# Queries and keys made with channels on partitions in a decoder layer: scores on row groups of 32, values of two pairs together

### What does this kernel compute?

```python
qkv = x @ W_qkv
q, k, v = jnp.split(qkv, 3, axis=-1)
bq = to_bhwnd(q) * dh ** (-0.5)                 # windows of 128 tokens
bk = look_around(to_bhwnd(k), 1, 0, -1.0, axis=2)   # the window and the one before
...
bq = bq * jnp.cos(q_freqs) + rotate_half(bq) * jnp.sin(q_freqs)
bk = bk * jnp.cos(freqs) + rotate_half(bk) * jnp.sin(freqs)
sim = jnp.einsum('bhwid,bhwjd->bhwij', bq, bk)
sim = jnp.where(mask, mask_value, sim)
attn = jax.nn.softmax(sim, axis=-1)
out = jnp.einsum('bhwij,bhwjd->bhwid', attn, bv)
out = out.transpose(...).reshape(b, n, h * dh)
return out @ W_out
```

### What was edited?

The columns of the q and k weights are reordered on the host, so that a unit of q or k covers four heads: first the first halves (32 channels) of the four heads, then their second halves. The unit is computed with these channels on partitions and all 256 tokens as columns: twelve matmuls of 256 columns, in two halves of a bank, in place of six of 512. The rotation then works between the two halves of the bank, and its table has channels on partitions. The transposes of a pair, their copies and the tile `qk_t` are gone. Scores are made for four heads in one step, on four row groups of 32, with two accumulated products (one for each half of the channels), into four banks. In the list, scores and mask of two pairs stand together, and so do the values of two pairs; the steps of the gated attention and some of the cross-attention are put at other places. While the weights are set up, part of them is staged in another tile.

```diff
-UNITS = [("q", 0, 0), ("k", 0, 0), ("q", 1, 0), ("k", 1, 0), ("v", 0, 0), ("v", 1, 0),
-         ("q", 0, 1), ("k", 0, 1), ("q", 1, 1), ("k", 1, 1), ("v", 0, 1), ("v", 1, 1)]
-UNIT_STEPS = [-5, -5, -4, -3, -3, -2, -1, -1, 0, 1, 1, 2]
+UNITS = [("q", 0, 0), ("k", 0, 0), ("v", 0, 0), ("q", 1, 0), ("v", 1, 0), ("k", 1, 0),
+         ("q", 2, 0), ("k", 2, 0), ("v", 0, 1), ("q", 3, 0), ("v", 1, 1), ("k", 3, 0)]
+UNIT_STEPS = [-3, -2, -2, -1, -1, 0, 1, 2, 2, 3, 3, 4]
...
-        put(t - 6, 9.0, "xT", b)
+        put(t - 4, 9.0, "xT", b)
...
+        for g in range(GROUPS):
+            put(t + 2 * g, 2.0, "scores", b, g)
+            put(t + 2 * g, 3.0, "mask", b, 2 * g)
+            put(t + 2 * g, 3.1, "mask", b, 2 * g + 1)
+            put(t + 2 * g, 3.5, "exp", b, 2 * g)
+            put(t + 2 * g, 5.0, "norm", b, 2 * g)
+            put(t + 2 * g, 7.2, "exp", b, 2 * g + 1)
+            put(t + 2 * g, 8.0, "norm", b, 2 * g + 1)
         for p in range(PAIRS):
-            put(t + p - 1, 8.0, "pair", b, p)
-            put(t + p, 2.0, "scores", b, p)
-            put(t + p, 3.0, "mask", b, p)
-            put(t + p, 3.5, "exp", b, p)
-            put(t + p, 5.0, "norm", b, p)
-            put(t + p + 1, 0.0, "turn", b, p)
-            put(t + p + 1, 6.0, "values", b, p)
-            put(t + p + 2, 1.5, "y", b, p)
+            g2 = t + p - p % 2
+            put(g2 + 1, 8.2 if p % 2 else 3.0, "turn", b, p)
+            put(g2 + 2, 4.9, "values", b, p)
+            put(g2 + 3, 1.5, "y", b, p)
...
-            put(t + 24 + 2 * i, 7.5, "m_values", b, i)
-            put(t + 25 + 2 * i, 0.7, "m_back", b, i)
+            put(t + 25 + 2 * i, 4.95, "m_values", b, i)
+            put(t + 26 + 2 * i, 0.7, "m_back", b, i)
         for h in range(HALVES):
-            put(t + 20 + h, 2.1, "m_scores", b, h)
-            put(t + 23 + h, 2.2, "m_again", b, h)
-            put(t + 23 + h, 3.2, "m_exp", b, h)
-            put(t + 20 + h, 3.3, "m_max", b, h)
+            put(t + 20 + h, 5.0, "m_scores", b, h)
+            put(t + 23 + h, 5.1, "m_again", b, h)
+            put(t + 23 + h, 5.2, "m_exp", b, h)
+            put(t + 20 + h, 5.3, "m_max", b, h)
...
@block.tensor, "unit"
+                        if UNITS[i] in TURNS:
+                            base = TURNS.index(UNITS[i]) * N
+                            for half in range(2):
+                                at = base + half * P
+                                for j, (mine, w) in enumerate(SPLIT_PRODUCTS):
+                                    for k in range(KC):
+                                        ins = nc.tensor.matmul(bank[:, half * N:(half + 1) * N],
+                                                               (wqkv_high, wqkv_low)[w][:, k, at:at + P],
+                                                               (x_t_high, x_t_low)[mine][:, k, :],
+                                                               start=(j == 0 and k == 0), stop=(j == 2 and k == KC - 1))
+                            ins.then_inc(ring.filled(*step), 1)
+                            continue
...
-                    elif name == "pair":
-                        pe.wait_ge(rot_done, b * len(TURNS) + 4 * (i // 4 + 1))
-                        bank = ring.take(pe, *step)
-                        for j in range(2):
-                            for t in range(T):
-                                ins = nc.tensor.transpose(bank[:, j * N + t * P:j * N + (t + 1) * P],
-                                                          qk_rot[:, t, j * E1 + i * P:j * E1 + (i + 1) * P], ident[:, :])
-                        ins.then_inc(ring.filled(*step), 1)
                     elif name == "scores":
-                        pe.wait_ge(pair_done, b * PAIRS + i + 1)
-                        bank = [ring.take(pe, "scores", b, 2 * i + e) for e in range(2)]
-                        q, k = ([qk_t[D1 * e:D1 * (e + 1), i % 2, j, :] for e in range(2)] for j in range(2))
-                        for e in range(2):
-                            nc.tensor.matmul(bank[e][:, 0:P], q[e][:, 0:P], k[e][:, 0:P], start=True, stop=True)
-                        for e in range(2):
-                            nc.tensor.matmul(bank[e][:, P:3 * P], q[e][:, P:2 * P], k[e], start=True, stop=True)\
-                                .then_inc(ring.filled("scores", b, 2 * i + e), 1)
+                        pe.wait_ge(rot_done, b * len(TURNS) + 2 * i + 2)
+                        bank = [ring.take(pe, "scores", b, 4 * i + j) for j in range(4)]
+                        slot = (b * GROUPS + i) % ROT_SLOTS
+                        quarter = [slice(D1 // 2 * j, D1 // 2 * (j + 1)) for j in range(4)]
+                        for t, (lo, hi) in enumerate(((0, P), (P, 3 * P))):
+                            for half in range(2):
+                                for j in range(4):
+                                    ins = nc.tensor.matmul(bank[j][:, lo:hi],
+                                                           qk_rot[quarter[j], slot, 0, half, t * P:(t + 1) * P],
+                                                           qk_rot[quarter[j], slot, 1, half, 0:(t + 1) * P],
+                                                           start=(half == 0), stop=(half == 1),
+                                                           tile_position=(D1 // 2 * j, 0))
+                                    if t == T - 1 and half == 1:
+                                        ins.then_inc(ring.filled("scores", b, 4 * i + j), 1)
...
@block.scalar
-                    elif name == "pair":
-                        ...
-                        copy(qk_t[:, i % 2, :, :].rearrange("p i n -> p (i n)"), step, pair_done)
...
@block.vector, "unit" of q or k
-                        nc.vector.tensor_tensor(dst[0], bank, cos, ALU.mult)
-                        nc.vector.tensor_tensor(dst[1], bank[:, :, ::-1, :], sin, ALU.mult).then_inc(halves_done, 1)
+                        cos = rope_s[:, n % 2, 0:1, :].to_broadcast([P, 2, N])
+                        nc.vector.tensor_tensor(qk_rot[:, group % ROT_SLOTS, n % 2, :, :], both(ring.bank(*step)), cos, ALU.mult)
+                        nc.vector.tensor_tensor(both(rope_sin[n % 2]), both(ring.bank(*step))[:, ::-1, :],
+                                                rope_s[:, n % 2, 1:3, :], ALU.mult).then_inc(halves_done, 1)
...
kernel()
+    w = arr("L0_attn_W_qkv")
+    w_qk = w[:, :2 * E1].reshape(C, 2, GROUPS, 4, 2, D1 // 2).transpose(0, 2, 1, 4, 3, 5).reshape(C, 2 * E1)
+    w_qkv = np.concatenate([w_qk, w[:, 2 * E1:]], 1)
```

More of the change, by code:

```diff
@@ L20 @@
 E1 = H1 * D1
-PAIRS = H1 // 2
+PAIRS, GROUPS = H1 // 2, H1 // 4
 H3, D3 = 16, 16
@@ L42 @@
 O_SLOTS = 2
-UNITS = [("q", 0, 0), ("k", 0, 0), ("q", 1, 0), ("k", 1, 0), ("v", 0, 0), ("v", 1, 0),
-         ("q", 0, 1), ("k", 0, 1), ("q", 1, 1), ("k", 1, 1), ("v", 0, 1), ("v", 1, 1)]
-UNIT_STEPS = [-5, -5, -4, -3, -3, -2, -1, -1, 0, 1, 1, 2]
+ROT_SLOTS = 2
+UNITS = [("q", 0, 0), ("k", 0, 0), ("v", 0, 0), ("q", 1, 0), ("v", 1, 0), ("k", 1, 0),
+         ("q", 2, 0), ("k", 2, 0), ("v", 0, 1), ("q", 3, 0), ("v", 1, 1), ("k", 3, 0)]
+UNIT_STEPS = [-3, -2, -2, -1, -1, 0, 1, 2, 2, 3, 3, 4]
 TURNS = [u for u in UNITS if u[0] != "v"]
@@ L84, in program_order @@
         put(t + 10, 1.0, "norm1", b)
[L85 to L88, removed]
+        put(t + 10, 9.0, "x1T", b)
+        put(t + 11, 5.6, "xq", b)
+        put(t + 12, 1.6, "cross_scores", b)
+        put(t + 12, 3.3, "cross_norm", b)
         put(t + 12, 9.0, "cross_turn", b)
         put(t + 13, 4.5, "cross_values", b)
-        put(t + 13, 9.0, "z2", b)
+        put(t + 13, 6.4, "z2", b)
         put(t + 14, 1.0, "norm2", b)
@@ L125, in banked @@
     name, b, i = step
-    if name == "scores" or name == "turn":
+    if name == "scores":
+        return [(name, b, 4 * i + j) for j in range(4)]
+    if name == "turn":
         return [(name, b, 2 * i), (name, b, 2 * i + 1)]
@@ L129, in banked @@
         return [(name, b, 2 * i), (name, b, 2 * i + 1)]
-    if name in ("xT", "cT", "x1T", "x2T", "fqT", "hT", "unit", "pair", "values", "xk", "xv", "xq", "fq", "fk", "fv",
+    if name in ("xT", "cT", "x1T", "x2T", "fqT", "hT", "unit", "values", "xk", "xv", "xq", "fq", "fk", "fv",
                 "cross_scores", "cross_turn", "cross_values", "m_turn", "m_values", "m_back", "gate", "ffn"):
@@ L183, in decoder_layer @@
         head_scale = sb("head_scale", P, H3)
-        rope_s = sb("rope_s", P, T, 2, 2, D1)
+        rope_s = sb("rope_s", P, 2, 3, N)
         mask_s = sb("mask_s", P, 3 * P)
@@ L192, in decoder_layer @@
         rope_sin = [sb(f"rope_sin{i}", P, BANK) for i in range(2)]
-        qk_rot = sb("qk_rot", P, T, 2 * E1)
+        qk_rot = sb("qk_rot", P, ROT_SLOTS, 2, 2, N)
         v1 = sb("v1", P, T, E1)
-        qk_t = sb("qk_t", P, 2, 2, N)
         scores = sb("scores", P, S_SLOTS, 3 * P)
@@ L252, in decoder_layer @@
         out_stored, ones_stacked = sem("out_stored"), sem("ones_stacked")
```

(55 more changed lines are left out.)

### What does the profiler show before the change?

One profiled execution on the slowest core, in us unless ns is written; L12 is line 12 of the kernel. 1 busy time (PEld: TensorE's weight loads), 2 busy tenths in 40 slices (PEclk: granted clock), 3 DMA queues, 4 the chain that ended last, 5 costly groups with the idle time before them and its releaser, 6 DMA issues.

```text
span 1489.6 us, 29002 instructions
## 1 busy us (share of the span) xinstructions
PE 1313.9 (88%) x8960; PEld 986.6 (66%) x8960; DVE 865.6 (58%) x2800; ACT 740.7 (50%) x2168; POOL 573.9 (39%) x919
## 2 busy tenths in 40 slices
PE   0898999998999989998999989998999989895665
PEld 0666767676777767676777767676777767663433
DVE  2434455656666665756566665656566666655543
ACT  2454545554645555454645555454645555562221
POOL 0433353435353443435353443435353443431200
PEclk9999999999999999999999999999999999998755
DMA  6000011010201111110201111110202011011110
GB/s 223 8 8 8 15 25 41 21 45 14 55 13 48 25 41 28 29 43 14 55 12 50 24 41 29 28 44 14 56 12 54 19 38 27 23 35 29 33 38 15
DMA packets 48741, 51.37 MB, mean 34 GB/s; under 512 B 15152, under 2 KB 35792, under 8 KB 48336
## 3 DMA queue, kind: packets, MB, share of 16 engines
q1 hardware_dynamic: 48592, 49.52, 12.9%
HBM read 19.83 MB, written 4.19 MB: 16 GB/s over the span
## 4 chain that ended last, share of the span: by engine, by line
PE 70%; DVE 12%; POOL 6%; issue 4%; SPq 3%; ACT 2%; DMA 0%; DVEq 0%; ACTq 0%; POOLq 0%
PE bank L538 18%; PE bank L513 8%; PE y_bank L588 5%; PE bank L521 5%; PE bank L576 4%; PE bank L680 4%; PE bank L565 4%; PE bank L547 4%; PE bank L557 3%; PE bank L555 3%; PE bank L505 3%; SPq L409 2%; POOL q_inv L491 2%; PE bank L629 2%; POOL probs L475 2%
## 5 line engine op out<-in xcount | busy, mean ns | idle before, releaser
L468 POOL TENSOR_TENSOR qk_rot<-qk_rot,rope_sin 128x512 f32<-128x512 f32 x128 | 163.7, 1279 | 472.4 <-DVE rope_sin L877 470.4
L475 POOL TENSOR_SCALAR probs<-probs,row_inv 128x128 f32<-128x128 f32 (+1 forms) x512 | 214.9, 440 | 197.4 <-DVE row_inv L893 195.9
L738 ACT ACTIVATE probs<-scores,neg_max 128x128 f32<-128x128 f32 (+1 forms) x512 | 225.9, 448 | 73.2 <-DVE neg_max L885 73.2
L796 ACT ACTIVATE m_probs<-bank 128x512 f32<-128x512 f32 x256 | 139.0, 596 | 234.0 <-PE bank L668 234.0
L885 DVE CUSTOM_DVE_ANT_0 scores<-bank,mask_s 128x128 f32<-128x128 f32 (+1 forms) x512 | 152.0, 352 | 123.8 <-PE bank L557 123.8
L749 ACT ACTIVATE probs_t<-bank 128x384 f32<-128x384 f32 x256 | 114.9, 494 | 107.7 <-PE bank L565 107.2
L901 DVE TENSOR_REDUCE m_max<-bank 128x2 f32<-128x512 f32 x256 | 164.1, 682 | 7.1 <-PE bank L653 6.9
L565 PE MATMUL bank<-ident,probs 128*128 128x128 f32 x768 | 113.9, 279 | 43.4 <-POOL probs L475 43.4
L538 PE MATMUL bank<-wqkv_high,x_t_high 128*128 128x512 f32 x384 | 141.1, 449 | 4.7 <-DVE h_rows L919 3.2
L491 POOL TENSOR_TENSOR q_inv<-q_ss,power 128x4 f32<-128x4 f32 x128 | 126.9, 1009 | 38.8 <-DVE q_ss L991 38.8
L588 PE MATMUL y_bank<-wout_s,o_t 128*128 128x256 f32 x512 | 137.6, 393 | 0.0
(11 more groups left out here) (145 smaller groups left out, 2389.1 us busy)
## 6 DMA issues: line engine op xcount, KB each, us to landing
fk_parts<-fk_high SPq DMA_DIRECT2D x256, 32.0 KB, 1.9
fq_parts<-fq_high SPq DMA_DIRECT2D x256, 32.0 KB, 2.0
x_in<-in_x SPq DMA_DIRECT2D x16, 256.0 KB, 2.7
z<-in_x SPq DMA_DIRECT2D x16, 256.0 KB, 2.7
c_in<-in_ctx_in SPq DMA_DIRECT2D x16, 256.0 KB, 3.0
fk_parts<-fk_low SPq DMA_DIRECT2D x128, 32.0 KB, 2.0
fq_parts<-fq_low SPq DMA_DIRECT2D x128, 32.0 KB, 2.0
out<-z SPq DMA_DIRECT2D x16, 256.0 KB, 2.1
```

What stands on the lines that cost most here:

```text
L468: nc.gpsimd.tensor_tensor(tile, tile, rope_sin[n % 2][:, :], ALU.add).then_inc(rot_done, 1)
L475: ins = nc.gpsimd.tensor_scalar(tile, tile, row_inv[:, n % STAT_SLOTS, t:t + 1], 1.0, ALU.mult, ALU.mult)
L738: ins = nc.scalar.activation(probs[:, n % P_SLOTS, lo:hi], scores[:, n % S_SLOTS, lo:hi], ACT.Exp, bias=neg_max[:, at, t:t + 1], scale=-1. ...
L796: nc.scalar.activation(m_probs[:, n % MP_SLOTS, :], ring.bank("m_again", b, m)[:, :], ACT.Exp)\
```

### What were the times without the change?

| what | before |
|---|---|
| time, median of 3 runs | 1489.42 us (1488.16 to 1493.9) |
| the profiled execution's own time | 1491.42 us |
| its span in the profile | 1489.6 us |
| TensorE matmul (PE) busy | 1313.9 us, 88%, 8960 instructions |
| TensorE weight load (PEld) busy | 986.6 us, 66%, 8960 |
| VectorE (DVE) busy | 865.6 us, 58%, 2800 |
| ScalarE (ACT) busy | 740.7 us, 50%, 2168 |
| GpSimd (POOL) busy | 573.9 us, 39%, 919 |
| share of PE in the chain that ended last | 70% |

### What did the forecast say?

The prediction took TensorE to bound the kernel and summed -56 + 9 + 20 - 9 + 12 = -24 us, from 1489.4 to 1465 us. The range was 1420 to 1525 us, with faster at 0.62.

### Did it help?

The kernel now needs 4.3% more time.

The changed kernel takes 1558.06 us (median of 4 runs, 1555.73 to 1558.31), the kernel before, measured beside it, 1491.66 us: over all runs a ratio of 1.043 (the two medians alone give 1.045), with a 95% interval of 1.039 to 1.047. The change makes the kernel 4.3% slower.

What follows compares the result with a forecast made beforehand.

Steps and rivals of the forecast that it cites:

- I add 12 us of new waits: Scores wanting four of seven banks at once, and VectorE masking four heads in a row: +12 us of waits.
- The sum of TensorE time, -36 us: TensorE time in pair transposes, scores, q and k units, and values: -56 + 9 + 20 - 9 us.
- The transposes of the pairs: Four transposes of each pair removed, 0.44 us, 128 times: 56 us less; nothing counted for ScalarE's copies.
- The score group: Scores of four heads: 32 instructions at 0.058 us, 1.84 us against 1.70, in 64 groups: +9 us.
- The units of q and k: Twelve matmuls of 256 columns for six of 512, 128 units: 0 to +45 us for weight loads, +20 taken.
- Values in a row, -9 us: Values of two pairs in a row save entering the column tiling, about 0.14 us, once in 64 groups: -9 us.
- The way to slower, 1565 us: Scores: row groups of 32 not overlapping, 3.4 us a group, adding 109 us instead of 9; slower had chance 0.28.

Runs made afterwards that it cites:

- twelve moves in all: Changed kernel with hT, gate, scaled, norm3, fqT, z2, ffn, sum3, squares, powers, z1 and norm1 moved in the list: 1399.93 us, 0.937 of before.
- five of the twelve moves: Kernel before, old arithmetic, with scaled, norm3, fqT, squares and power moved in the list: 1517.45 us, 1.015 of before.

### Why was the prediction wrong?

The main cause of the slower time is the order of the list, not the new arithmetic: TensorE was busy 17 us less (1297.1 against 1313.9) and idle 84 us more. The change put steps of TensorE right behind what VectorE's list would reach late. Moving two groups of steps and nothing else (hT, the transposes of the gated attention's result, with gate behind it; and VectorE's scaled and norm3, which stood ahead of the masks) took the changed kernel from 1558.06 to 1457.97 us; twelve moves in all took it to 1399.93 us, 6% below the kernel before.

- **"I add 12 us of new waits" for the scores.** This is the term that failed. TensorE's idle time rose by 84 us (175.7 to 259.3). 50.8 us of waiting came from the transposes of h_rows, which the change put right behind m_back, the step that h_rows is made from. The new place of m_back stood in the diff, and I didn't cost it: with VectorE's list in front of it, 0.47 us of VectorE work came up to 3.5 us late, in each of 16 batches. 49.7 us came from m_scores waiting for banks whose masks stood behind "scaled" and "norm3" on VectorE; 25.1 us of such waits were there before, at another step. With hT alone moved the kernel took 1510.56 us, with scaled and norm3 alone 1500.77 us. The two waits account for some 75 of the 84 us; the wait for probabilities fell from 43.4 to 6.9 us, and smaller new waits took its place. Four heads at a time aren't what makes the second wait: with scaled and norm3 behind the masks it was gone, with four banks still in use, and the old arithmetic with two banks at a time waited 49.4 us for masks when m_values and m_back alone were moved.
- **No term for the clock.** The forecast took all durations at the full clock and put nothing for what follows a gap. Behind gaps of 3 to 4 us the granted clock fell to 0.50 (1.2 GHz): behind one wait for h_rows the score group took 2.88 us in place of 1.52, and the unit behind it 2.42 in place of 1.62. In all this is some 51 us: 1297.1 us busy, against 1245.8 for the same instructions once two waits were moved out of the way. With 3.4 us of useless transposes put into the gap before h_rows the kernel was 34 us faster, 1523.82 us: the slow stretch follows TensorE's idleness.
- **The sum of TensorE time, -36 us.** The sign was right and the size too small: at about equal clock TensorE was busy 1245.8 us instead of 1313.9, so 68 us less. The transposes of the pairs, put at 56 us, are gone; no run takes them out alone. The score group was put at 1.84 us, by the price of an instruction with its weight load, and took 1.52 (1.70 for two pairs before): -12 us instead of +9. The units of q and k gained from their places: nearly all units stood behind a tiled step before, and half of these do now, which I estimate from these times at some 9 us less. Not foreseen: m_scores (the score matmuls of the gated attention) lost its place behind another row-tiled step and costs 0.43 us instead of 0.23, 128 times, +26 us.
- **Values in a row, -9 us,** because two pairs next to each other enter the column tiling once. Right in kind: the second pair takes 0.65 us in place of 0.58, which is 0.43 + 0.22 against 0.58 + 0.22, so 64 x 0.15 = 10 us. With the values apart again (and hT, gate, scaled and norm3 moved) the kernel took 1480.89 us instead of 1457.97, more than this price, at a slower clock. The Trainium skill, "TensorEngine Tiling (Array Packing)", section "Key Properties", says that a change of tiling mode drains TensorE. By that rule each entry has a price, and the trace agrees: 0.15 to 0.22 us for the values, 0.20 us for m_scores.
- **The way to slower, 1565 us.** It was near the measured time by luck, for a reason that wasn't there: row groups of 32 that don't overlap would have made a score group 3.4 us, and it took 1.52. Even with the instructions of one head, all on one row group, next to each other in the program a group took only 0.12 us more, and the kernel, with hT, gate, scaled and norm3 moved, 1456.14 us against 1457.97. The Trainium skill, "TensorE: Matmul & The Clock Gate", section "LDWEIGHTS (loading the stationary operand)", gives the time of a weight load by its columns alone, 107 ns for 128 of them, whatever the rows. By that figure 32 loads one after another would take an estimated 3.4 us; the trace has 32 instructions with their loads in 1.52 us, and the four loads of a set start within 0.02 us, so loads on different row groups overlap here.

Nothing points to data movement or to the amount of VectorE's work: in the stretch from 600 to 780 us the DMA engines were busy 0.12 of the time before and after, and VectorE was busy 55% of the span, 58% before. What isn't settled: why the old kernel with m_values and m_back at the new places, and nothing else, lost as much as 128 us (1621.35 us). The new 38.8 us wait for h_rows, 24 us more for the masks and 9 us more for probabilities make up its longer idle time; why the masks were later, and all of the 58 us of longer busy time, stay open. It isn't shown either how much of the 6% the old arithmetic could gain by moves of its own: five of the twelve moves made it 1.5% slower (1517.45 us), and others weren't tried.

### What carries over to other kernels?

Where every engine works through one list in order, a diff that moves steps has to be read for each pair of producer and consumer: how much TensorE work lies between them, and what stands ahead of the producer on its own engine, also when that engine is half idle. Cost gaps like these, of 3 to 4 us on TensorE, twice: the wait, and the stretch at half clock behind it. Before an arithmetic change is dropped as slower, compare TensorE's busy time at equal clock: here it had fallen by 68 us, and moving steps alone turned 4% slower into 6% faster.

### What did the runs show of the hardware?

- Doing more can be faster: 30 transposes of no use in a 3.5 us gap, 16 times, took the kernel from 1558.06 to 1523.82 us, and the granted clock stayed at 1.00 behind such a gap (754 to 763 us), where it had been 0.50.
- Entering another tiling costs some 0.15 to 0.22 us at full clock, so the neighbours of a tiled step belong to its price: the same four m_scores instructions took 0.23 us behind scores on two row groups and 0.43 us behind a column-tiled step, and an untiled unit took 1.42 us behind an untiled step and 1.62 behind four row groups.
- Thirty-two float32 instructions on four row groups of 32, half of them with 256 columns, took 1.52 us, in sets of four that start within 0.02 us of each other: 0.11 us a set with 128 columns passing, 0.22 us with 256. The order of the row groups changed the whole by 0.12 us.
